# One order string for a whole period of a steady region, with each lane at its own phase

### What does this kernel compute?

```python
def topk_heads(x, ctx, Wq, Wk, Wv, Wo, H, topk):     # layers 1 (8 heads of 64, topk 64) and 3 (16 heads of 8, topk 32)
    q, k, v = split(x @ Wq, H), split(ctx @ Wk, H), split(ctx @ Wv, H)
    s = q @ k.T * scale                              # 256 x 256 for every head
    s = where(s >= kth_largest(s, topk), s, -inf)
    return merge(softmax(s) @ v) @ Wo

for b in range(8):                                   # x: (8, 256, 128), ctx: (8, 256, 128), float32
    for layer in range(4):
        x = x + tanh(g_xattn[layer]) * cross_attention[layer](layernorm(x), ctx)
        x = x + tanh(g_ffn[layer]) * experts[layer](layernorm(x))
# cross_attention: 0 Performer (linear attention, 16 heads), 1 top-k heads, 2 plain softmax heads (16), 3 top-k heads
# experts: 0 attention + 8 linear experts (top 2), 1 8 gated experts + shared, 2 8 GELU experts (FF 512) + shared,
#          3 attention whose q, k, v, o are each a mixture of 16 projections
```

### Which lines change?

The two strings become one, ORDER, of 272 Q, 159 P and 112 M: the steps of one whole period. All steps of a lane over the six periods are put behind each other, and ORDER is repeated until the lanes are empty. In the first pass the first 69 Q, 32 P and 19 M are skipped, so each lane stands at its own phase in the string. The steps of a `rest` or `mix` may thus be emitted behind the first steps of the next `heads`. Since objects are all made ahead of emission now, each semaphore's share of counts is fixed when a stage is made (the second argument of `k.sem`). Waits are added where the order of the pieces used to imply a dependence: VectorE at the start of layer 2's attention waits for the gated experts, and ScalarE and GpSimd at the start of layer 1 wait for the last product of the `wide` selection before. No computing instruction is added, removed or resized. The diff is cut; the hunks left out only add counts to `k.sem` calls.

```diff
--- before.py
+++ after.py
@@ -54,14 +54,13 @@
     "QQQPQQQPQQQPQPPPPQPQQPPQQPPPPPPPPPQQPPQQPPQPQPQQQPPPQQQPPPPPPQPQQQQQPPQPPQPQPQQQPQQPQQQPQQPQPQQPQQQPPQQQPQQPQQ"
     "QQPPQQQPPQQQPPPQQQQQPPPPQQQQPPPPPQPQQQPPQPQPPPPPPPPQPPPPPQQQPPQQQQQQPQQQQQQQQQPQQPQQQPQPPPQQQQQQQQQQQQQQPPPQQQ"
     "QQPPPQQQQQPPPQQPPPPPQQQQPQP")
-ORDER_HEADS = (
-    "PPMQMPQQQQPQQPQQQPQQMQPPQQMMPPQQMMMPPQQQQPMQQQPQMPQQQQPMQQQPMQPQQQMMPPQPMMQQMMQQPPPQQQQPPMMQQQPPPPPPPMMPPPPQMP"
-    "QQQMQQPMPQPPPPPPPMPPMQPQQPQQQQMPQPMQQQPQPQQPQQQQPQQQQQPQQQPQQQMQQPQQQMPQQQQQMPQQQMPQQQQQPQQQQMPQQQPQQMQQQQMPPP"
-    "QQQQQPPPPQQQQMQQQPQPPPMPPQQQQPMQPMMQM")
-ORDER_WIDE = (
-    "PMMQQMPMPQPMPQQQQMMPPQPQPMMMMPMPMPQMQPMQPMMMMMQMPMMMMMMPMQQPQMPQQQQMPMPQQQQMPQQMPQQQPMPQQQMPMQQQPMMMQQQQPPQPPQ"
-    "QQQPMMQQPQQMQPPQQMMPPQQQQMPQQQQMQQQPPQQMQQQPQPQPQMPPMMMMMQPQQPPPMMMPPPQQQQPQQMQPPQQPPQQQQQMPPPQQQQQQMPQQQQQQQQ"
-    "QQPPPMMQQQQQPPQQQPMMMMQQQPQQQQQQMQPQQQQPPQQQQQQMMMPPQQMPPPPQQQQPQP")
+ORDER = (
+    "QPMQMPQPPQMMMQPQQQQPQPQPQPQPMQQPQPQQPQQQQQMQMPQQQQQQQPQQPMQPQQQQQPQQQQMPQQQPMMMPQQQMQPQPQPQQQMQMQQPQQPPQPMMPQPQP"
+    "QQPPQQQPMQQMPQQQQPQQQQMQQPMPQQMPQPMMQQMMQQPPQPQPQQPMQPQQQQQPPQPQMQMQQQPMQMPQPQPQMMQMPPMMQPQQPMQPQQQPMPPMPPPPMPMP"
+    "PPQQPQQQQMQPQPMQPPPPQPPPMPQPQQQMQQMPQMPQQPQPQQQPQQPQQQPQPQQQPQQQQQQQQMPQMPQQPQQQQQMPQMQPQQQQQPQQQQMQPQPQMQPPQPQP"
+    "QPQQQQMPQQQPQQQQMQQPQPPPQPQPQMQQPQMQMMMPQPPQPPQQQMMQMQPPMPQMPQMPQMQMMPMQMPQPQMPMPQMQPMQMPMMMMMMPMMQMMMPMQPMQQPQM"
+    "QPQMPQMQQPMQQMQPQQQQMQPMQPQPMQQPMQPMQQQPQMQQQPQQQMMPQQPMPQPQMPMQQQQPMQQQPQMPQQQPQMQPQQPQPPMPMPM")
+SKIPPED = {'Q': 69, 'P': 32, 'M': 19}
 ORDER_HEADS_2 = (
     "QQQPPQQQQQQPQPPPPQQPPQQQQPQQQQQPPPPPPPPPQQPPQPQPPPQPPQQPPQQPPPPPQPPPQQQQQPQQPQQPQQPQQQPQQPQQQPPQQQQPQQQQPQQQPP"
     "QQQQPQQPQQQPPQQQQPPQQQQPPQQQQQQPPPPPQQQQPPPPPQPQQQQPPPPQPPPPPPPPPPQQQPQQQQPPPQQQQQPQQQPPPPPPQQQQQQQQQQPPPQQQPQ"
...
@@ -85,19 +84,20 @@
 class Signal:
 
 
-    def __init__(self, counter):
+    def __init__(self, counter, steps):
         self.counter, self.base = counter, counter.total
+        counter.total += steps
 
     def at(self, n):
 
         return self.counter.sem, self.base + n
 
     def one(self):
-        self.counter.total += 1
+
         return self.counter.sem, 1
 
     def landed(self):
-        self.counter.total += 16
+
         return self.counter.sem, 16
 
...
@@ -148,14 +148,14 @@
         self.lasting = max(self.lasting, sem.num)
         return sem
 
-    def sem(self, name):
+    def sem(self, name, steps):
 
         if name not in self.sems:
             sem = self.block_ctx.enter_context(self.nc.semaphore(name))
             self.first = sem.num if self.first is None else min(self.first, sem.num)
             self.last = sem.num if self.last is None else max(self.last, sem.num)
             self.sems[name] = Counter(sem)
-        return Signal(self.sems[name])
+        return Signal(self.sems[name], steps)
 
     def end_block(self):
...
@@ -391,12 +391,12 @@
         self.oT = work.oT
         self.den, self.tiny, self.o = k.sb(f"att_rden{side}", [P, NT, H]), k.sb(f"att_tiny{side}", [P, NT, H]), self.ln.y
         n = "perf_"
-        self.chain = Chain(k.sem(n + "dve"))
-        self.ksq_ready, self.v_ready = k.sem(n + "ksq_ready"), k.sem(n + "v_ready")
-        self.proj_ready, self.exp_ready, self.kf_ready = k.sem(n + "proj"), k.sem(n + "exp"), k.sem(n + "kf")
-        self.q1_ready = k.sem(n + "q1")
-        self.a_ps, self.a_copied, self.a_masked = k.sem(n + "a_ps"), k.sem(n + "a_copied"), k.sem(n + "a_masked")
-        self.pv_done, self.oT_copied, self.back = k.sem(n + "pv"), k.sem(n + "oT"), k.sem(n + "back")
+        self.chain = Chain(k.sem(n + "dve", 8))
+        self.ksq_ready, self.v_ready = k.sem(n + "ksq_ready", 1), k.sem(n + "v_ready", 1)
+        self.proj_ready, self.exp_ready, self.kf_ready = k.sem(n + "proj", 8), k.sem(n + "exp", 4), k.sem(n + "kf", 2)
+        self.q1_ready = k.sem(n + "q1", 16)
...
@@ -809,8 +809,9 @@
 class PlainHeads(Units):
     RING = 4
 
-    def __init__(self, k, side, layer, x, ctxT, banks, tag, gate=None, router=None, before=None, start=None):
+    def __init__(self, k, side, layer, x, ctxT, banks, tag, gate=None, router=None, before=None, start=None, gated=None):
         self.name = f"heads{layer}"
+        self.gated = gated
         self.k, self.x, self.banks, self.layer, self.gate = k, x, banks, layer, gate
         self.before, self.start = before, start
...
@@ -1026,6 +1027,8 @@
     def dve(self, dve, s):
         nc = self.k.nc
         if s == 0:
+            if self.gated is not None:
+                dve.wait_ge(*self.gated.chain.done.at(1))
             yield from self.ln.dve_stats(dve)
         if s == 1:
             self.ln.dve_scale(dve, self.start and self.start.ln)
...
@@ -1053,12 +1056,13 @@
 class WideStart(Units):
 
 
-    def __init__(self, k, side, x, ctxT, banks, tops, before, weights=None):
+    def __init__(self, k, side, x, ctxT, banks, tops, before, weights=None, wide=None):
         self.name = "start1"
...
@@ -1089,6 +1093,8 @@
     def act(self, act, s):
         nc, b = self.k.nc, self.banks
         if s == 0:
+            if self.wide is not None:
+                act.wait_ge(*self.wide.pv_done.at(H1))
             for half in range(2):
                 act.wait_ge(*self.proj.at(2 * half + 2))
                 nc.scalar.activation(self.tops.kT[:, 2 * half:2 * half + 2, :], b[2 + half][:, :],
...
@@ -1108,6 +1114,8 @@
 
     def pool(self, pool, s):
         if s == 0:
+            if self.wide is not None:
+                pool.wait_ge(*self.wide.pv_done.at(H1))
             self.k.nc.gpsimd.memset(self.tops.wide_v[:, :, :, HD1:], 1.0).then_inc(*self.padded.one())
             self.ln.pool(pool)
             pool.wait_ge(*self.padded.at(1))
...
@@ -2392,11 +2400,11 @@
 
 
     def __init__(self, k, i, first=None, rest=None):
-        self.k, self.batch, self.load, self.first, self.rest = k, i, k.sem("load"), first, rest
+        self.k, self.batch, self.load, self.first, self.rest = k, i, k.sem("load", 48), first, rest
 
     def begin(self, sp):
         if self.first is not None:
-            sp.wait_ge(*self.first.linear.chain.done.at(self.first.linear.chain.n))
+            sp.wait_ge(*self.first.linear.chain.done.at(2))
         if self.rest is not None:
             sp.wait_ge(*self.rest.start.proj.at(2))
...
@@ -2474,11 +2482,11 @@
 class RestOfChunk2(Chunk):
 
 
-    def __init__(self, k, i, tops, start, slots_free):
+    def __init__(self, k, i, tops, start, slots_free, gated):
         x, ctxT, b = k.x[i % 3], k.ctxT[i % 3], k.psum[0:4]
         self.gelu = GeluExperts(k, "P", "a", x, b, 6, tops.spare, slots_free)
         self.start = HeadsStart(k, "P", 3, x, ctxT, b, tops, self.gelu)
-        self.stages = [PlainHeads(k, "P", 2, x, ctxT, b, "b", gate=2, start=start), self.gelu, self.start]
+        self.stages = [PlainHeads(k, "P", 2, x, ctxT, b, "b", gate=2, start=start, gated=gated), self.gelu, self.start]
 
     def sync(self, sp):
...
@@ -2512,18 +2520,28 @@
         next(under_way[stage])
 
 
-def run_steps(block, chunks, order, loads=None):
-
-    steps = interleaved(chunks, order)
+def rolled(lanes, order, skipped):
+
+    lanes, skipped, steps = {letter: iter(lane) for letter, lane in lanes.items()}, dict(skipped), []
+    while lanes:
+        for letter in order:
+            if skipped.get(letter, 0) > 0:
+                skipped[letter] -= 1
+            elif letter in lanes:
+                step = next(lanes[letter], None)
+                if step is None:
+                    del lanes[letter]
+                else:
+                    steps.append(step)
+    return steps
+
+
+def run_steps(block, steps, syncs):
 
     @block.sync
     def _(sp):
-        if loads is not None:
-            loads.begin(sp)
-        for c in chunks:
-            c.sync(sp)
-        if loads is not None:
-            loads.finish(sp)
+        for sync in syncs:
+            sync(sp)
...
@@ -2552,8 +2570,9 @@
 
 def run_block(k, chunks, order, loads=None):
 
+    around = [[loads.begin], [loads.finish]] if loads is not None else [[], []]
     with k.nc.Block() as block:
-        run_steps(block, chunks, order, loads)
+        run_steps(block, interleaved(chunks, order), around[0] + [c.sync for c in chunks] + around[1])
     k.end_block()
 
...
@@ -2689,17 +2708,21 @@
         c2 = Chunk2(k, 0, even)
         run_block(k, [Chunk1(k, roomy, odd, c2.end), c2], ORDER_WIDE_2, Loads(k, 2))
         wide, rest, mix, loads = None, None, None, None
+        lanes, syncs = {"Q": [], "P": [], "M": []}, []
+        for i in range(2, NB):
+            first = FirstOfChunk2(k, i - 1, wide and wide.top, mix and mix.mix)
+            heads = Chunk3(k, narrow, even, first.end, wide and wide.top, rest and rest.start)
+            zero = Chunk0(k, i, odd, rest=rest, mix=mix and mix.mix, loads=loads, wide=wide and wide.top)
+            mix = Chunk4(k, i - 2, heads.top, first.gated)
```

(93 more changed lines are left out.)

33 lines of the change are left out of this document (18 added, 15 removed).

### What does the profiler show before the change?

One profiled execution on the slowest core, in us unless ns is written; L12 is line 12 of the kernel. 1 busy time (PEld: TensorE's weight loads), 2 busy tenths in 40 slices (PEclk: granted clock), 3 DMA queues, 4 the chain that ended last, 5 costly groups with the idle time before them and its releaser, 6 DMA issues. The chain is left out here.

```text
span 2299.5 us, 41471 instructions
## 1 busy us (share of the span) xinstructions
PE 1966.4 (86%) x12569; PEld 1561.2 (68%) x12569; DVE 1950.7 (85%) x7828; ACT 1469.7 (64%) x3637; POOL 945.0 (41%) x1374
## 2 busy tenths in 40 slices
PE   5778788889998899888998799888998889788677
PEld 4555567656976578656986579766886569667456
DVE  1289897989989898998989899898989989796982
ACT  3546477776777667776677667676577766477341
POOL 3232213544264434554165433554255542443441
PEclk9989999999999999999999999999999999899798
DMA  4000101000100101001100101001010001001000
GB/s 188 1 8 1 35 23 34 1 8 28 56 4 1 35 6 54 1 1 35 47 12 1 35 1 56 4 1 35 24 36 1 1 29 56 31 1 56 1 3 3
DMA packets 29503, 55.03 MB, mean 24 GB/s; under 512 B 2914, under 2 KB 10082, under 8 KB 28642
## 3 DMA queue, kind: packets, MB, share of 16 engines
q1 hardware_dynamic: 29282, 52.37, 7.0%
HBM read 51.31 MB, written 1.05 MB: 23 GB/s over the span
## 5 line engine op out<-in xcount | busy, mean ns | idle before, releaser
L265 DVE MATCH_REPLACE8 top_work<-top_eight,top_work 128x256 f32<-128x256 f32 x1664 | 667.9, 409 | 0.0
L267 DVE MAX8 top_eight<-top_work 128x8 f32<-128x256 f32 x1664 | 617.7, 413 | 0.2
L305 POOL TENSOR_TENSOR top_p<-top_p,top_rest 128x512 f32<-128x512 f32 x192 | 244.0, 1271 | 221.2 <-ACT top_rest L298 221.2
L850 PE MATMUL bank<-workP 128*128 128x256 f32 x1024 | 274.2, 392 | 38.4 <-ACT att_pP L990 31.8
L990 ACT ACTIVATE att_pP<-bank,att_tinyP 128x256 f32<-128x256 f32 x512 | 215.6, 479 | 65.7 <-DVE att_tinyP L1039 65.0
L850 PEld LDWEIGHTS bank<-workP 128*128 128x128 f32 x1024 | 177.9, 191 | 82.0 <-POOL workP L1012 34.9
L1039 DVE TENSOR_REDUCE att_tinyP<-bank 128x2 f32<-128x512 f32 x256 | 173.1, 680 | 20.1 <-PE bank L850 19.0
L645 PE MATMUL bank<-top_qk 128*128 128x256 f32 x512 | 146.1, 411 | 49.5 <-ACT top_p L286 41.9
L267 DVE MAX8 top_lead<-bank 128x8 f32<-128x256 f32 x384 | 144.8, 419 | 44.8 <-PE bank L645 23.5
L298 ACT ACTIVATE top_rest<-top_work,top_nmax 128x256 f32<-128x256 f32 x384 | 174.0, 507 | 10.3 <-DVE top_work L265 9.8
L286 ACT ACTIVATE top_p<-bank,top_nmax 128x256 f32<-128x256 f32 x384 | 159.6, 470 | 27.0 <-POOL top_nmax L273 18.0
(11 more groups left out here) (365 smaller groups left out, 4600.3 us busy)
## 6 DMA issues: line engine op xcount, KB each, us to landing
gelu_w<-in_pack3w SPq DMA_DIRECT2D x72, 256.0 KB, 3.0
top_qk<-in_pack3w SPq DMA_DIRECT2D x72, 256.0 KB, 2.8
pack<-in_pack SPq DMA_DIRECT2D x1, 4352.0 KB, 19.7
pack<-in_pack SPq DMA_DIRECT2D x1, 2266.0 KB, 9.8
pack<-in_pack SPq DMA_DIRECT2D x1, 1028.0 KB, 7.4
mix_wb<-in_ctx SPq DMA_DIRECT2D x1, 1024.0 KB, 4.8
x_in<-in_x SPq DMA_DIRECT2D x8, 128.0 KB, 2.1
ctx_tok<-in_ctx SPq DMA_DIRECT2D x8, 128.0 KB, 2.4
```

The lines of the kernel that those rows point to most:

```text
L265: ins = nc.vector.match_replace(self.work[:, u % 2, j, :], eight, src, GONE)
L267: ins = nc.vector.max(eight, src)
L305: self.k.nc.gpsimd.tensor_tensor(v, v, self.rest[:, :, :], ALU.subtract).then_inc(*self.p_ready.one())
L850: mm = self.k.nc.tensor.matmul(self.banks[u % 2][:, j * T:(j + 1) * T], self.q1[:, u % self.RING, j * P:(j + 1) * P], self.kT, start=True, ...
```

### How long did it take before?

| | |
|---|---|
| time, median of 3 runs (range) | 2301.85 us (2301.77 to 2303.06) |
| the profiled execution: its own time, its span | 2301.27 us, 2299.5 us |
| TensorE matmul busy | 1966.4 us (86%) |
| VectorE busy | 1950.7 us (85%) |
| ScalarE busy | 1469.7 us (64%) |
| GpSimd busy | 945.0 us (41%) |
| mean granted TensorE clock | 0.96 |

### What happened to the run time?

Faster: a run takes 1.6% less time than it did.

The changed kernel takes 2266.93 us (median of 4 runs, 2258.86 to 2270.72) against 2301.81 us before (2301.27 to 2303.06). The ratio is 0.9843, 95% interval 0.9816 to 0.9870: 1.6% faster, about 35 us, three times the 12 us that were forecast and outside the stated range. The profiled execution took 2266.98 us, with a span of 2265.2 us.

A forecast was written before the change was run, and what follows sets the result against it. The prediction took VectorE, busy in nearly all of most steady stretches, as the bound. 1.3 us at the wrap plus 0.7 us at the middle seam made 2 us a period, 6 x 2 = 12 us, or 2290 us (2271 to 2306).

The forecast's parts named there:

- That VectorE's idle time is the place to look: Steady region: VectorE idles 13.4 us a period where kinds of piece meet, about 80 us over six periods.
- That the other parts of the change cost nothing: Whole kernel: instructions stay the same apart from a few semaphore waits that should long be satisfied; only order moves.
- The shift is small, within five steps: Steady region: at equal positions of Q, lanes P and M stand within five steps of where they stood.
- The wrap: Period's end: P's next layer starts with three Q steps to come, covering 2.5 us idle, 1.3 us counted as kept.
- The middle seam: Mid-period: P's experts close up to five Q steps earlier, M's first mixing steps spread over more; 0.7 us a period.
- The inside of the pieces: Stretches of a period away from the two seams: the forecast's sum held no gain for them.
- The lead-in and the drain: Before and after the six periods: both stay, as all lanes start near the same letter of the first pass.
- The rival of new waits at a few places: VectorE waits for one more result per half period: 12 waits of 1 us, 2314 us; slower by over 0.2%: 0.15.

### Why the direction was right and the size three times too small

The gain is VectorE's idle time between dependent steps, taken away by a new order of steps inside the pieces, which the two old strings could have held as well. Most of it came around the seam in the middle of the period, where `heads` gives way to `wide`: with the new positions there and just behind it alone the kernel took 2275.76 us, ratio 0.9882, about 27 of the 35 us. The direction was right in part by luck, as the larger of the two terms of the forecast was worth nothing.

- **That VectorE's idle time is the place to look: right.** VectorE's idle time fell from 24.6 to 15.6 us a period and its period from 264.9 to 256.7 us, with the busy times of all engines nearly as they were.
- **That the other parts of the change cost nothing: right.** The old order in the new machinery, with all added waits, ran at 0.9999 of the kernel before.
- **"The shift is small, within five steps": wrong, and no measure of the gain.** At every sixteenth Q step the two orders do lie within five steps of each other. At all Q positions, lane P stands up to 11 steps elsewhere (at Q step 47: 26 P steps ahead before, 37 after), and lane M up to 15 (at Q step 148: 70 before, 55 after). But the two M steps below, worth 3.0 us a period, moved by only four Q steps, at a place where the lanes are within five steps of where they stood. A few steps moved a little were worth more than the 2 us a period of the whole forecast.
- **The wrap, counted with 1.3 us a period for steps that cross it: wrong, the crossing was worth nothing.** With the new order but no step crossing a seam the kernel took 2261.61 us, ratio 0.9803, and its periods were as short as with the crossing (256.3 and 256.7 us). VectorE's wait at the wrap for the first scores (L267 on L645) fell from 13.5 to 5.2 us in five periods in the whole change, and to 2.3 us without the crossing. The first of P's steps that cross stands four Q steps ahead of the wrap, not three.
- **The middle seam, counted with 0.7 us a period: the mis-sized term, 5.4 us measured.** VectorE there waited for TensorE's transposes of the last heads (L795, 16.6 us in five periods, up to 4.0 us at once). The first selection of the next piece stood behind L795 in VectorE's program, and its scores behind the transposes in TensorE's. Two steps of lane M hold the first half of these transposes, with L795 and the product behind it. Putting them alone back into their old place, ahead of the next piece's first selection, made each period 3.0 us longer. The Trainium skill, "Perfetto Trace Analysis", section "Tensor Engine Instruction (MATMUL, LD_WEIGHTS)", says that VectorE is a strict FIFO. The trace agrees: L348, which aggregates the statistics that L345 had finished by 1308.8 us, ran only at 1314.73, behind L795 and its wait of 4.00 us. The number that should have been formed is the time across the seam, not the count of Q steps moved: from L1791 (the gated experts' result added to x) to the first selection it was 5.6 us in the mean of the five periods and is 3.4 us after. This step accounts for 2.2 of the 5.4 us; the rest around the seam was not told apart.
- **The inside of the pieces, counted with nothing: wrong.** All new positions except those around the middle seam gave 2.9 us a period. In the whole change the wait of lane M's maximum for TensorE (7.8 us in five periods) went, and the gated experts' waits for ScalarE fell from 11.4 to 5.8 us. At the wrap, VectorE's wait for the first scores (L267 on L645) was 5.0 us in five periods with all but the middle positions new, and 13.9 us with the middle ones alone new. Part of what these waits gave was paid back, as some VectorE instructions took longer in their new places: with all but the middle positions new its idle time fell by 5.3 us a period and its busy time grew by 2.4. How much each of these waits gave was not told apart.
- **The lead-in and the drain, counted as unchanged: not quite.** In the profiled executions the five periods gave 41.1 us and the first one 5.4, but the lead-in was 7.9 us longer and what follows the periods 4.3. Why is open.
- **The rival of new waits at a few places, 2314 us: real, though small in this order.** The changed kernel has one such new wait, of lane M's router for TensorE (L1388), 6.9 us in five periods. With the new positions around the middle seam but P's next three steps left in the old ones, VectorE waited 4.7 us a period for layer 2's scores, and the kernel took 2315.48 us, 0.3% more than the kernel before.

TensorE's granted clock goes along with the order at this seam. Two stretches of the kernel before at the middle seam (start and end, length, busy us of PE, PEld, DVE, ACT and POOL with their instructions, granted clock, DMA share, GB/s):

```profile
1300.00:1305.00 5.00, 2.75 (x10) 1.33 (x11) 4.64 (x15) 3.25 (x9) 2.81 (x5) 1.00 0.26 79
1305.00:1310.00 5.00, 4.15 (x16) 3.42 (x17) 0.97 (x3) 3.00 (x8) 1.99 (x2) 0.68 0.01 2
```

and, in order of time (start, duration, instruction), TensorE in them, and TensorE and VectorE one seam of this kind two periods earlier:

```profile
1307.15 3.42 PE L1086 MATMUL bank<-yTP,pack 128*128 128x256 f32 x8
...
776.58 1.89 PE L1086 MATMUL bank<-yTP,pack 128*128 128x256 f32 x8
...
780.73 0.26 DVE L795 RECIPROCAL top_rden<-bank 128x16 f32<-128x16 f32 x1 [2.29 <-PE bank L144]
```

The kernel after, the same two views:

```profile
1282.00:1287.00 5.00, 4.04 (x18) 2.27 (x16) 4.20 (x18) 3.33 (x8) 2.32 (x3) 1.00 0.26 79
1287.00:1292.00 5.00, 4.63 (x34) 3.14 (x34) 2.11 (x9) 2.87 (x7) 1.78 (x3) 1.00 0.05 10
...
1287.89 1.89 PE L1090 MATMUL bank<-yTP,pack 128*128 128x256 f32 x8
```

Before, TensorE was busy for 2.75 of the 5 us from 1300 to 1305, and then the granted clock was 0.68 of full over the next 5 us, that is 1.2 GHz for most of them; the eight projections that the first selection waits for took 3.42 us. After, it was busy 4.04 of 5 us from 1282 to 1287, stayed at 2.4 GHz, and the same eight took 1.89 us, as they did at all five of these seams. The Trainium skill, "TensorE: Matmul & The Clock Gate", Part 1, says that the array's clock is halved when TensorE has been idle and is full again after activity. The traces agree on the two levels and on the price, 3.42 against 1.89 us for the same eight matmuls; but TensorE had not stood still ahead of the fall, it was busy for 2.75 of 5 us.

The clock is a part of the gain at this seam, not all of it, and the five periods before let the two be told apart. In three of them the eight ran at the lower clock and L795 waited 4.0 us; in the other two they ran in 1.89 us (one at 776.58) and it still waited 2.29 us. So the lower clock made 3 x 1.7 = 5.1 of the 16.6 us of L795's waits. The step from L1791 to the first selection took 4.6 us before and 3.4 us after at the full clock, so of the 2.2 us a period that it lost about 1.2 are the order itself, and about 1.0 the clock that came back with it. These are estimates from the traces for this one step. In the two periods at 1.89 us the clock had fallen a few us earlier (0.66 over 771 to 776), and what that cost was not measured by itself.

### What carries over to other kernels?

When engines run long programs in order, compare two orders at every position, and look first for short dependent steps that stand ahead of ready long work where pieces meet; then read the time from one piece's last long step to the next one's first, over several periods, as the clock can differ from one to the next. A handful of steps decides: two steps moved here were worth 3.0 us a period, and three steps left two or three selection steps late turned a gain of 1.2% into a loss. Here a larger form for the order (one string for two) gave nothing that a new order in the old form did not, so search the form that is there first.

### What did the runs show of the hardware that was not expected?

Unchanged code ran at different granted clocks, and that moved the time by some microseconds. From 121 to 370 us both kernels run the same program ahead of the steady region. Before, the stretch was

```profile
121.00:370.00 249.00, 203.98 (x1218) 156.78 (x1215) 233.96 (x942) 153.51 (x380) 69.84 (x105) 0.92 0.07 23
```

and after

```profile
121.00:370.00 249.00, 204.22 (x1166) 156.42 (x1166) 227.16 (x912) 146.42 (x362) 66.27 (x100) 0.89 0.07 22
```

At the lower clock less was done in it (1166 matmuls, not 1218), and the last selection ahead of the steady region came at 376.7 us, not 368.8. So the profiled run lost some 8 us there of what the steady region gained. Over the eight profiled executions (two kernels, six experiments) the lead-in ended between 368.8 and 378.1 us, at clocks from 0.92 down to 0.89. With the old order behind it in the new machinery it ended at 371.8 us, and with the new order without the crossing at 378.1 us. Whether the change has a part in that stays open.

Some VectorE instructions took longer in the new order, though they are the same. One adds the experts' result to x, close to the wrap. In the five periods before it took 0.49 us, and after 1.47 us:

```profile
L1909 DVE SCALAR_TENSOR_TENSOR x<-moe_accP,tanh_g,x x5: 483/485/486, 640.9 to 1699.4; 128x256 f32<-128x256 f32 x5
...
898.67 1.47 DVE L1917 SCALAR_TENSOR_TENSOR x<-moe_accP,tanh_g,x 128x256 f32<-128x256 f32 x1 [1.23 <-POOL moe_accP L1564]
...
898.60 1.27 POOL L2096 TENSOR_TENSOR mix_z<-mix_wb,mix_rest 128x512 f32<-128x512 f32 x1
```

In the kernel after it starts 0.07 us behind the start of a GpSimd product of 1.27 us and ends just after it. That the product is the cause is an argument, not shown by a run. This one instruction gave back 1.0 us a period, so busy time, too, can depend on the order.
